# The turn of the normalised tokens behind the value products of its slot, in six local attention layers

**Profiler page.** The page is one execution under the profiler, slowest core; times in us unless marked ns, Lnnn a source line. Parts: engine busy times, 40 slices in busy tenths (PEclk is TensorE's granted clock), DMA queues, the critical chain, the costliest instruction groups (busy, mean ns, idle before and its releaser), DMA issues. The chain is left out here.

```text
span 5172.1 us, 126690 instructions
## 1 busy us (share of the span) xinstructions
PE 4078.9 (79%) x45549; PEld 2392.3 (46%) x45678; DVE 3239.9 (63%) x5957; ACT 2680.8 (52%) x5510; POOL 1243.4 (24%) x2886
## 2 busy tenths in 40 slices
PE   2004767876668888596997579999999999999997
PEld 1003333332332222243443337777777777777775
DVE  7996444544437676534555327777777777777775
ACT  2034723554547667361224436666666666666665
POOL 0011200111201111110000134444444444444443
PEclk6557977987879999796998679999999999999998
DMA  2000020000010000002441000000000000000000
GB/s 57 0 0 1 2 69 23 1 1 1 1 33 2 1 2 1 11 1 57 140 137 51 5 23 28 6 10 24 6 28 6 6 28 6 10 24 6 28 6 11
DMA packets 60833, 110.22 MB, mean 21 GB/s; under 512 B 11399, under 2 KB 43251, under 8 KB 59164
## 3 DMA queue, kind: packets, MB, share of 16 engines
q1 hardware_dynamic: 59558, 101.70, 6.8%
q0 software_dynamic: 784, 1.80, 0.2%
HBM read 96.06 MB, written 1.74 MB: 19 GB/s over the span
## 5 line engine op out<-in xcount | busy, mean ns | idle before, releaser
L676 DVE TENSOR_REDUCE minus_max<-banks 128x1 f32<-128x512 f32 (+4 forms) x1152 | 605.7, 569 | 320.7 <-PE banks L571 314.4
L641 ACT ACTIVATE probs<-banks 128x512 f32<-128x512 f32 (+4 forms) x1152 | 581.1, 557 | 339.0 <-PE banks L609 336.6
L2961 POOL TENSOR_TENSOR loc_cos_part<-loc_cos_part,loc_sin_part 128x512 f32<-128x512 f32 x388 | 494.3, 1274 | 672.0 <-DVE loc_sin_part L3390 671.4
L3034 PE MATMUL banks<-loc_w_qkv,loc_shifted 128*128 128x256 f32 x1552 | 391.4, 395 | 15.4 <-DMA loc_adder_of<-loc_head_ones 15.4
L609 PE MATMUL banks<-q_stack,k_stack 64*128 64x512 bf16 (+3 forms) x1152 | 255.3, 382 | 97.1 <-DMA q_stack<-max_rows 69.6
L3423 DVE TENSOR_TENSOR loc_headsT<-banks,loc_sum_inv 128x512 f32<-128x512 f32 x192 | 132.5, 690 | 291.5 <-ACT loc_sum_inv L3295 291.5
L3034 PEld LDWEIGHTS banks<-loc_w_qkv,loc_shifted 128*128 128x128 f32 x1552 | 282.1, 192 | 55.0 <-DMA loc_w_qkv<-in_L_ffn_Wqkv_dram 15.7
L622 PE MATMUL banks<-probs,pair_rows 128*32 128x512 f32 (+3 forms) x2304 | 295.5, 589 | 0.0
L3415 DVE TENSOR_REDUCE loc_minus_max<-banks 128x4 f32<-128x384 f32 x386 | 196.9, 551 | 153.3 <-PE banks L3101 152.5
L700 POOL CAST max_parts<-minus_max 128x8 bf16<-128x8 f32 x192 | 36.4, 189 | 1043.2 <-DVE minus_max L676 1043.2
L1987 PE MATMUL banks<-identity,srt_b 128*128 128x128 f32 x64 | 11.3, 321 | 344.4 <-DVE srt_b L2267 344.4
(11 more groups left out here) (524 smaller groups left out, 9305.9 us busy)
## 6 DMA issues: line engine op xcount, KB each, us to landing
expert_share<-limited_rows SPq DMA_DIRECT2D x136, 256.0 KB, 3.9
expert_w<-in_L_ffn_pairs_dram SPq DMA_DIRECT2D x84, 192.0 KB, 2.3
loc_w_qkv<-in_L_ffn_Wqkv_dram SPq DMA_DIRECT2D x7, 1536.0 KB, 8.3
expert_share<-grouped_rows SPq DMA_DIRECT2D x32, 256.0 KB, 4.0
q_stack<-max_rows SPq DMA_DIRECT2D x384, 3.0 KB
loc_v_edge<-loc_v SPq DMA_DIRECT2D x192, 32.0 KB, 1.8
fixed_w<-in_L_ffn_experts_dram SPq DMA_DIRECT2D x8, 514.5 KB, 3.7
loc_pack<-in_L_ffn_pack_dram SPq DMA_DIRECT2D x6, 537.5 KB, 4.0
```

The source lines that it names most:

```text
L641: nc.scalar.activation(probs[(a % 2) * C + k][e][0:kn, q0:S], t_bank[e][0:kn, q0:S], ACT.Exp, scale=scale).then_inc(s["exp_done"], 1)
L676: nc.vector.tensor_reduce(minus_max[:, u, e, qs[0]:qs[0] + len(qs)], view, AX.X, ALU.max, negate=True).then_inc(s["max_done"], 1)
L2961: nc.gpsimd.tensor_tensor(cos_part[:, tiles, :], cos_part[:, tiles, :], sin_part[:, tiles, :], ALU.add).then_inc(s["summed"], 1)
L3034: ins = nc.tensor.matmul(g.bank[3 * j][:, (t % 2) * QK:(t % 2 + 1) * QK], xs[:, t * P:(t + 1) * P], w_qkv[:, ds(at, QK)], start=True, stop ...
```

**Timings so far.**

| what | value |
|---|---|
| runs | 5182.78, 5172.68, 5179.90 us (median 5179.9) |
| span of the profiled execution | 5172.1 us (nearest timed run 5172.68 us) |
| TensorE matmul busy, whole span | 4078.9 us (79%) |
| VectorE busy | 3239.9 us (63%) |
| ScalarE busy | 2680.8 us (52%) |
| GpSimd busy | 1243.4 us (24%) |
| mean granted TensorE clock | 0.883 |

**Reference program.**

```python
def attn_layer(x, Wqkv, qs, ksc, Wo):
    q, k, v = ...                                   # 16 heads of 64
    q, k = l2norm(q) * qs, l2norm(k) * ksc          # then rotary
    out = local_attention(q, k, v)                  # windows of 32, softmax
    return out @ Wo

def ffn_layer(x, g, bln, W1, b1, W2, b2):
    mu = x.mean(-1, keepdims=True)
    var = ((x - mu) ** 2).mean(-1, keepdims=True)
    xn = (x - mu) / jnp.sqrt(var + 1e-05) * g + bln
    hg = xn @ W1 + b1
    a, gate = jnp.split(hg, 2, -1)
    return a * jax.nn.gelu(gate, approximate=False) @ W2 + b2

for i in range(DEPTH):                              # DEPTH = 6
    x = attn_layer(shift_tokens(x), Wqkv[i], q_scale[i], k_scale[i], Wo[i]) + x
    x = ffn_layer(shift_tokens(x), ln_g[i], ln_b[i], W1[i], b1[i], W2[i], b2[i]) + x
```

**Change tried.**

`turn_z(f)` moves from in front of `values(n, u)` to behind it, in TensorE's order of slot 3. No other engine's order changes, nor any instruction or wait.

```diff
                             if hp == 2:
                                 turn_shifted(f)
-                            if hp == 3:
-                                turn_z(f)
                             if hp == 4:
                                 pe.wait_ge(s["pack_loaded"], (f // B) * 16 + 16)
...
                             if hp == 6:
                                 feed_back(f)
                         values(n, u)
+                        if f is not None and hp == 3:
+                            turn_z(f)
```

**Outcome.** About level: a run takes 0.24% less time than it did.

The changed kernel takes 5163.4 us (median of 19 runs, 5158.5 to 5168.7) against 5175.1 us before, timed beside it (19 runs, 5170.2 to 5182.8). The ratio is 0.9976, 95% interval 0.9969 to 0.9983: about 12 us faster, with an interval of 9 to 16 us. The profiled execution has a span of 5161.6 us, at a mean granted TensorE clock of 0.883, as before.

What follows compares the result with a forecast made beforehand. A ring over TensorE, ScalarE and the vector engine was taken to bound the local layers; 0.47 us per slot times 23 gave 10.8 us, discounted to 9 us. Predicted 5171 us, range 5161 to 5182.

Steps and rivals of the forecast that it cites:

- a ring: Local layers, 23 slots: no engine alone sets the pace; TensorE stalls 1.09 us for z in slot 3, 25.6 us together.
- Only a part of TensorE's gain counts: TensorE wins over 1 us, but the next slot's rotations hang on the inverse sums, so only 0.47 us per slot count.
- Where the turn would start: Slot 3: value products through 2.67 us after the direct product's band, so the turn starts at 4150.74 instead of 4150.48.
- The sum: Turn at 4150.74, 0.75 us to the copy, 0.78 us copy: logarithm at 4152.30 instead of 4152.77; times 23, 10.8 us.
- discount for the sequencer: The turn's wait behind the value products might cost another 0.1 to 0.2 us, leaving 6 to 9 us; 9 taken.
- The chances: For the whole kernel: faster by over 0.2% 0.43, within 0.2% 0.47, slower by over 0.2% 0.10.
- The other side: Exponentials or edge transfer hold the value products; copy delays the logarithm, 18 us added, about 5198 us; slower chance 0.10.

**Why the prediction was right.**

**What bounds the slot: right.** It was said that in slot 3 of each batch a ring sets the pace, a chain over several engines that closes on itself from slot to slot: TensorE stalls for the normalised tokens (z) before it turns them, the value products come late, and with them ScalarE's logarithm and inverse of their sums, for which the vector engine waits to start the next slot's rotations. The runs show it from two sides. With a constant tile turned in the old place instead of z, which leaves z unused and so takes away the stall and no other work, the kernel fell from 5178.7 to 5150.2 us (23.9 us from the first z to the last in the traces). With the row maxima delivered 0.83 us sooner to TensorE in the changed kernel (GpSimd's splitting of them cut to its first step), nothing was won (ratio to before 0.9973, as against 0.9976 of the change alone). So the main cause is shown: the 1.1 us in which TensorE waited for z is now filled by the value products, and what of it reaches the ring is the 0.59 us by which the logarithm starts sooner behind the band product (L3094, which opens the direct score products in every slot), 4.11 us instead of 4.70, in each of 23 slots.

**Only a part of TensorE's gain counts: right.** TensorE was forecast to win over 1 us and the ring 0.47. The changed order puts the turn and the copy of its result between the value products and the logarithm. With that copy moved behind the next slot's squares the logarithm started at 2.79 us instead of 4.11, and the kernel took 5150.7 us, a ratio to before of 0.9950 instead of 0.9976 (by the traces 10.4 us from the first to the last z). The same move in the old order was worth nothing (ratio 0.9998, 0.9988 to 1.0008): there the copy ended before the value products did.

**Where the turn would start: right.** 2.67 us behind the band product was taken from a slot with nothing in between; the changed kernel has 2.68.

**The size: a little too small.** The sum said 0.47 us per slot and 10.8 us in all, and 9 us were forecast after a discount for the sequencer. The traces show 0.60 us per slot, 13.9 us from the first to the last z, and the timed runs 12 us. The sum has a slip: its own terms, a turn at 4150.74, 0.75 us to the copy and 0.78 us for it, end at 4152.27 and not at 4152.30, so they give 0.50 us per slot. Two terms were mis-sized. The copy was put down with its full duration of 0.78 us ahead of the logarithm; in the changed kernel the logarithm starts 0.68 us behind the start of the copy (4147.89 and 4148.57), since the two instructions of ScalarE, which follow each other without a wait, overlap by 0.10 us. The page "ScalarE: Activation LUTs" of the Trainium skill, in the section "What ACT_TABLE_LOAD costs", says that back-to-back activations overlap by about 93 ns; the 0.10 us of this trace agrees. And the discount of 0.1 to 0.2 us for the turn's wait behind the value products, for which no row was named, did not come: the turn started 2.68 us behind the band product where 2.67 had been forecast without it.

**The time and the chances: partly luck of the base.** 5171 us were forecast and 5163.4 measured, near the lower end of the range of 5161 to 5182. The forecast was counted from a median of 5179.9 us over three runs; 19 runs of the same kernel beside the changed one have a median of 5175.1. So of the 7.6 us between forecast and measurement 4.8 lie in the base and about 3 in the gain (9 forecast, 12 measured). The chances leaned slightly to a change within 0.2% (0.47 against 0.43 for faster); the ratio of 0.9976 lies just beyond, and its interval (0.9969 to 0.9983) reaches over that border.

**The other side: did not come.** The slower case supposed that exponentials or the edge transfer would hold the value products. They start 1.14 us behind the band product in the changed slot (4145.60 and 4144.46), without a wait behind the direct product, and before the change they started 3.00 us behind it.

**Not foreseen:** TensorE, which begins the next projection 3.17 us behind the band product (4147.63 and 4144.46) where before it had begun it 4.58 us behind (4152.65 and 4148.07), now waits 0.76 us for the row maxima. It costs nothing in the change, since TensorE still waits 0.34 us for the vector engine's rotations two slots on, ahead of slot 5's band product. It limits the next step: with the copy moved as well, the logarithm came 1.32 us sooner, but that wait of 0.34 us was then gone, TensorE ran without a wait from the row maxima's products in slot 4 to the band product of slot 5, and only 0.45 us per slot reached the end. The kernel with the constant tile meets the same limit (from the band product of slot 3 to that of slot 5 both take 20.16 us, the changed kernel 20.58). That it is the row maxima that hold TensorE there is read from the traces; no run took them away in these kernels.

**What to carry to other kernels.**

Work put in front of a batch of products must be charged with its wait, not with its duration: here 0.66 us of transposes cost 1.1 us more in stall, and moving them behind work that was ready hid it. Then follow what consumes them on the next engine: an in-order copy that was off the path stands on it once its source comes last, and should move with it. To price such a move, find the instruction of the other engine that starts the next round and add up starts to it, with back-to-back instructions counted by the distance of their starts, then multiply by the rounds. Look also at what is left of the waits on the other path, for they bound the gain: TensorE's last wait on the vector engine was 0.34 us, and the next step, which took 1.32 us off ScalarE's path, won 0.45.

**What the runs showed of the hardware.**

In the local layers TensorE's matmuls look busy for 98% of the time (1822 of 1860 us from 3240 to 5100 us before, 1828 of 1860 in the changed kernel, both at a granted clock of 1.00). The profile of the kernel before, stretch 3240 to 5100 us (columns: length, then busy us and instructions of TensorE's matmuls, its weight loads, VectorE, ScalarE and GpSimd, granted clock, DMA share, GB/s):

```profile
3240.00:5100.00 1860.00, 1822.44 (x31425) 1336.30 (x31416) 1364.96 (x2405) 1205.75 (x2684) 802.31 (x1482) 1.00 0.05 14
```

The share does not say whether TensorE sets the time at a given place. With ScalarE's copy of the turned tokens moved in the kernel before, the band product of slot 4 came 0.32 us later; with GpSimd's split of the row maxima cut short in the changed kernel it came 0.55 us sooner; and both left the time where it was. But the slack is small: 0.24 us per batch ahead of slot 5's band product before, 0.34 in the changed kernel, none in the changed kernel with the copy moved as well, where from the row maxima on TensorE's own work fills the two slots. And the missing 2% count: they are 37.6 us here, most of them the waits for z (25.6 us over all 23 slots), and a change that adds and removes no work won 13.9 us by the traces.

The page "Perfetto Trace Analysis" of the Trainium skill, in the section "Identifying the Most-Contended Engine", warns that the busy share of matmuls is no good measure of how close TensorE is to its peak. No run here measures that distance.

In the changed kernel the copy of zT lasts 0.78 us and ScalarE's next instruction starts 0.68 us behind the copy's start: there two instructions that follow each other without a wait overlap by 0.10 us.
